# Two quarters of a small weight product moved behind the first up products

**Profile.** How to read it: one execution, slowest core, us unless ns; L and a number is a source line. 1 busy time by engine, 2 the same in 40 slices (tenths; PEclk the granted TensorE clock), 3 DMA queues, 4 the chain that set the end, 5 groups by cost and what they waited for, 6 DMA issues and landing times.

```text
span 490.7 us, 6468 instructions; the slowest of 8 cores (487.1 to 490.7 us)
## 1 busy us (share of the span) xinstructions
PE 479.7 (98%) x2524; PEld 404.3 (82%) x2524; DVE 313.5 (64%) x491; ACT 165.4 (34%) x264; POOL 61.3 (12%) x39
## 2 busy tenths in 40 slices
PE   6899999999999999999999999999999999999997
PEld 2478888888888888888888889998788887999997
DVE  1799989953645465364655789977785105586564
ACT  1352265453213222222142222433122130655441
POOL 0000000000000000000000002025131012384640
PEclk9899999999999999999999999999999999999999
DMA  8990164806420102402040201000000024355421
GB/s 213 304 325 25 58 190 127 228 20 180 143 87 24 63 0 61 155 0 68 20 163 9 85 1 60 1 1 0 1 0 1 1 86 173 130 171 215 168 91 43
DMA packets 27549, 45.30 MB, mean 92 GB/s; under 512 B 1536, under 2 KB 16384, under 8 KB 27264
## 3 DMA queue, kind: packets, MB, share of 16 engines
q1 hardware_dynamic: 27520, 44.90, 29.0%
HBM read 39.13 MB, written 5.77 MB: 91 GB/s over the span
## 4 chain that ended last, share of the span: by engine, by line
PE 90%; DVE 4%; DMA 3%; issue 1%; SPq 1%; ACT 0%; DVEq 0%
PE mix_pj L1228 9%; PE ffn_gate L509 6%; PE ffn_down L533 6%; PE ffn_gate L510 6%; PE ffn_lin L509 6%; PE ffn_down L534 6%; PE ffn_lin L510 6%; PE ffn_down L535 6%; PE ffn_lin L511 6%; PE ffn_gate L511 6%; PE mix_row L1228 3%; PE mix_lv L1311 3%; DMA ffn_wide<-in_ww 2%; PE ffn_down L470 2%; PE ffn_lin L918 2%; PE ffn_lin L917 2%
## 5 line engine op out<-in xcount | busy, mean ns | idle before, releaser
L712 DVE TENSOR_TENSOR x<-x,ffn_down 128x512 f32<-128x512 f32 x64 | 43.3, 685 | 21.0 <-PE ffn_down L535 20.5
L1228 PE MATMUL mix_pj<-xt,mix_w 128*128 128x256 f32 (+1 forms) x336 | 56.1, 320 | 0.0
L614 ACT ACTIVATE ffn_silu<-ffn_gate 128x512 f32<-128x512 f32 x32 | 19.1, 598 | 97.0 <-PE ffn_gate L511 97.0
L1228 PEld LDWEIGHTS mix_pj<-xt,mix_w 128*128 128x128 f32 x336 | 47.5, 190 | 3.9
L1212 POOL MEMSET mix_r<- 128x1024 f32 x2 | 1.8, 954 | 298.3 <-DVE x L712 298.3
L697 DVE TENSOR_TENSOR ffn_wide<-ffn_silu,ffn_lin 128x512 f32<-128x512 f32 x16 | 11.0, 686 | 31.9 <-issue 16.0
L1547 DVE TENSOR_TENSOR mix_r<-mix_r,mix_decay 64x256 f32<-64x256 f32 x32 | 18.4, 576 | 12.1 <-PE mix_lv L1311 11.4
L509 PE MATMUL ffn_gate<-xt,wb 128*128 128x512 f32 x64 | 25.4, 397 | 0.0
L533 PE MATMUL ffn_down<-ffn_wb,ffn_hid_hi 128*128 128x512 f32 x64 | 25.0, 391 | 0.0
L509 PE MATMUL ffn_gate<-xt,ffn_wb 128*128 128x512 f32 x64 | 25.0, 390 | 0.0
L510 PE MATMUL ffn_gate<-xt,wb 128*128 128x512 f32 x64 | 24.9, 389 | 0.0
(11 more groups left out here) (214 smaller groups left out, 1192.3 us busy)
## 6 DMA issues: line engine op xcount, KB each, us to landing
raw<-in_w1g SPq DMA_DIRECT2D x16, 512.0 KB, 5.1
raw<-in_w3g SPq DMA_DIRECT2D x16, 512.0 KB, 6.0
raw<-w2p SPq DMA_DIRECT2D x14, 512.0 KB, 6.3
ffn_fly<-in_w2t SPq DMA_DIRECT2D x4, 1024.0 KB, 8.9
w2p<-ffn_flown_out SPq DMA_DIRECT2D x8, 384.0 KB, 4.2
x<-in_x SPq DMA_DIRECT2D x4, 512.0 KB, 11.0
ffn_wide<-in_wxt SPq DMA_DIRECT2D x4, 256.0 KB, 6.7
ffn_wide<-in_ww SPq DMA_DIRECT2D x4, 256.0 KB, 8.0
```

Of the source, the lines that this page charges most:

```text
L614: nc.scalar.activation(silu[:, h, :], gate[h][:, :], ACT.Silu).then_inc(silu_done, 1)
L712: nc.vector.tensor_tensor(tile, tile, down[t][:, :], ALU.add).then_inc(added, 1)
L1228: last = nc.tensor.matmul(psum, lhs[a][:, kk, lcols], rhs[e][:, kk, rcols], start=(i == 0), stop=(i == len(steps) - 1))
```

**Starting point.**

| | before |
|---|---|
| median of 3 runs | 491.62 us (491.39 to 513.78) |
| the profiled execution | 492.69 us, span 490.7 us |
| TensorE busy | 479.7 us (98%) |
| VectorE, ScalarE busy | 313.5 us (64%), 165.4 us (34%) |
| granted clock of TensorE, mean | 0.997 (slowest core) |
| chain that ended last | 90% TensorE, 4% VectorE, 3% DMA |

**Computes.**

```python
def ffn(x):                                   # called on layernorm(x), twice
    hidden = silu(x @ W1.T) * (x @ W3.T)      # D = 512 -> H = 2048: the "up" products
    hidden = fwht(hidden)                     # Walsh-Hadamard transform over H
    return hidden @ W2.T                      # the "down" products

x = x + 0.5 * ffn(layernorm(x))
xn = layernorm(x, gamma, beta)
w = sigmoid((xn @ Wx) @ Ww + bw)              # decay
k, v, r = xn @ Wk, xn @ Wv, sigmoid(xn @ Wr)
x = x + scan(k, v, w, r) @ Wout
x = x + 0.5 * ffn(layernorm(x))
```

**Modification.** The loads of chunk 0 and of group 0 and 1 change places with those of Wx and Ww. On TensorE, two quarters of Wx @ Ww come ahead of the transposes of chunk 0, and two behind the up products of step 0. ScalarE and VectorE follow: the split of group 1's weights and the copies of the product come behind step 0's work.

```diff
-    LATE_SMALL = KD - 1
+    BEFORE_TURN = 2
+    BEFORE_UP = 2
@@ sync
             load_wx(0)
             load(had_sb[:, :], had, had_loaded)
-            load_wx(1)
             load_x(0)
             load(ident_sb[:, :], ident, ident_loaded)
+            load_wx(1)
+            load_ups(0)
+            load_x(1)
             load_wx(2)
-            load_ups(0)
+            load_ups(1)
             load_wx(3)
-            load_x(1)
             load_w2(0)
-            load_ups(1)
             load_w2(1)
@@ tensor
-            for k in range(LATE_SMALL):
+            for k in range(BEFORE_TURN):
                 small_products(k)
             pe.wait_ge(ident_loaded, 16)
             for j in range(TPC):
                 transposes(j, tr_bank[0][j], j + 1, transposed)
-            for k in range(LATE_SMALL, KD):
+            for k in range(BEFORE_TURN, BEFORE_UP):
                 small_products(k)
@@
                 if n == 0:
+                    for k in range(BEFORE_UP, KD):
+                        small_products(k)
                     for j in range(TPC):
 
                         pe.wait_ge(wxw_copied, j + 1)
@@ scalar
-            for m in range(KD):
-                act.wait_ge(wxw_done, m + 1)
-                nc.scalar.activation(wxw_sb[:, m, :], down[m][:, :], ACT.Copy).then_inc(wxw_copied, 1)
-            ups_high(1)
@@
                     if n == 0:
+                        ups_high(1)
+                        for m in range(KD):
+                            act.wait_ge(wxw_done, m + 1)
+                            nc.scalar.activation(wxw_sb[:, m, :], down[m][:, :], ACT.Copy).then_inc(wxw_copied, 1)
@@ vector
             normalize(statistics(1), 1)
-            up_low(1, 0)
-            up_low(1, 1)
@@
                         if (n, h) == (0, 1):
+                            up_low(1, 0)
+                            up_low(1, 1)
                             lows(1)
```

**After the run.** Change in run time: +1.2%.

The changed kernel is slower: 498.58 us as a median of 5 runs (496.91 to 517.09), and against the kernel before the ratio is 1.0123, 95% interval 1.009 to 1.0156. That is about 6 us, where 2.2 were predicted, and outside the predicted range. (In some executions of either kernel a few cores run at a lower clock throughout and the time is about 512 us or more; ratios leave these out.)

A forecast was written before the change was run, and what follows sets the result against it. TensorE (98% busy) was taken as the bound: the opening goes from 39.25 to 41.15 us, +1.9 us, with perhaps 0.5 us more for low clock, and the loss stays. Forecast 493.8 us, range 490.8 to 496.6.

The forecast's parts named there:

- The low clock: Second quarter: 5.40 us after an idle stretch, against 3.60 later; start of step 0's up products: perhaps 0.5 us more.
- the early tokens: Opening: first tokens come about 1.8 us earlier, last normalized tile at about 16.4, but transposes wait for the second quarter, about 17.8.
- idle 2 us ahead of the up products: Between transposes and step 0's up products: TensorE idles 2 us where it had the last quarter's products before.
- the loss stays to the end: Behind the opening: TensorE has nearly no slack, so the +1.9 us, perhaps 0.5 more, is not recovered.
- From the start of the transposes to the up products: Opening: 3.75 us, taken from the kernel before, so the up products start at about 21.6 us.
- The base of the sum: Opening of the kernel before: 39.25 us, with up products from 26.59 to 37.5 and the second chunk's transposes behind them.
- The second quarter's operands: Opening: now loaded behind the first tokens, there at about 12.4 us; TensorE idles some 3 us from about 9.5.
- the 1.9 us forecast: Opening, to the end of the second chunk's transposes: 41.15 us against 39.25, before the possible 0.5 us for low clock.
- The late copies and loads: Product copies beside the last quarter delay nothing much; next groups' loads, at 40 instead of 27 us, meet needs 20 us away.
- The way to a faster kernel that was named: Second quarter at 11 us, full clock, done by 14.5; up products at 19; kernel 490.9 us; no chance of its own.

**Why the prediction was wrong.**

The main cause first. TensorE sets the end of this kernel, and the change leaves it without operands twice in its first 22 us: it waits for the second of the four quarters of the product Wx @ Ww, whose data are now loaded behind the first tokens, and it waits between the transposes of the first tokens and the first up products, where the kernel before did its last quarter. On the median core that is 4.3 us of idle time instead of 0.5. The low clock that follows makes the same work take 31.5 us instead of 29.4. The transposes of the second chunk start at 40.6 instead of 34.3 us, and what lies behind them takes 453.2 to 454.8 us in the changed kernel and 453.2 to 454.5 in the one before. The changed kernel with its third quarter put back ahead of the first up products, and with the load of that quarter moved forward, had 2.2 us of idle time and a granted clock of 0.999 or 1.000 on every core in the traced execution, and took 493.05 us: 2.6 us were lost instead of 6.

- **Slower, and through these two waits.** The prediction said that the early tokens gain nothing, as TensorE would be held by the second quarter, that it would idle 2 us ahead of the up products, and that the loss stays to the end. That held. From the start of the transposes to the up products it reckoned 3.75 us, and 3.85 were measured on the slowest core.
- **The base of the sum was the step that failed first.** The prediction took the kernel before as 39.25 us at the end of the second chunk's transposes (37.5 at their start), from its slowest core in one execution. That core had waited 1.93 us for the operands of its third quarter, which then took 5.40 us. On the other seven cores that quarter waited 1.3 us at most and took about 3.7 us, and these transposes started at 33.9 to 35.8. The execution was not typical either: in others the kernel before took 490.4 to 491.6 us, and in this one 492.69. What one core of eight had lost before, the change spread to seven of eight. Between median cores it costs 6.3 us, not 1.9.
- **The low clock was mis-sized in the changed kernel.** For the second quarter the prediction had counted it, 5.40 us; five of the eight cores took 5.2 to 5.4 there and three 3.70. At the up products it was given 0.5 us. They took 12.6 us on the slowest core (22.87 to 35.49), and on six of the eight, where 10.9 were reckoned: 1.7 us. With both idle stretches filled by products of no use, the granted clock was 1.000 on all eight cores and the kernel took 494.86 us, 3.5 us of filler included. The page "TensorE: Matmul & The Clock Gate" of the Trainium skill, section "Part 1: The HAM clock gate", has the throttled clock as the default that activity releases, with 1.2 and 2.4 GHz as the two levels and about 427 ns from start to start at 512 columns at the lower one. The trace agrees: 0.43 us from start to start in the slow stretch, against 0.23 in the fast one.
- **The second quarter's operands came later.** 12.4 us was predicted; it started at 12.1 to 13.8 us across the cores, and at 13.79 on the slowest.
- **How the terms add up.** Between the two slowest cores the transposes of the second chunk start 5.0 us later (42.36 - 37.34), which is the 1.9 us forecast, 1.4 for the operands and 1.7 for the clock. Against the latest of the other seven cores of the kernel before (35.77) it is 6.6 us, and the 1.6 us more are the base that was too high.
- **The late copies and loads** were expected to cost nothing much, and no cost of theirs is seen: behind the second chunk's transposes the median core takes 453.3 us in both kernels.
- **The way to a faster kernel that was named,** a second quarter at 11 us and at full clock, did not come about: even without any low clock, on one core, the second quarter started at 12.50 and 4.0 us were lost.

What stays open: why the two idle stretches lower the clock on one core and not on another with much the same gap. Core 3 idled 1.48 us and core 1 3.17 us ahead of a second quarter of 3.70 us, core 0 idled 1.85 us and had one of 5.40. Open too is a wait of TensorE for ScalarE near 410 us, 0.9 us on the slowest core: three cores of the changed kernel have it and two of the kernel before, and it makes up the rest of the 5.9 us between the two slowest spans.

**What to carry to other kernels.**

When work that fills a wait is moved, ask what TensorE does in that wait afterwards, and whether the filler's operands are there: with the third quarter in the gap and its load moved forward the kernel lost 2.6 us (ratio 1.0053); with the quarter in the gap and its load left late it lost 6.7 us, and with all loads in their old order but two quarters still behind the up products 7.2 us. Read all cores before taking one as the base: the slowest core of a profiled execution can carry a loss that the median of the runs doesn't have. And price an idle stretch near the start at more than its length: here 3.8 us of idle time brought about 2 us of low clock with them.

**What the runs showed of the hardware.**

- Idle stretches of under 2 us were followed by a low clock on some cores. On the slowest core of the changed kernel TensorE resumed after 1.94 us of idle time, and 1.3 us later some 3 us at half clock began (granted 0.66 over 5.03 us, start to start 0.43 instead of 0.23 us). Core 0 had the same 1.94 us in the same place and no low clock behind it, but 5.40 us for the quarter that followed a gap of 1.85 us.
- In that trace the idle stretch itself reads 1.00 and the low clock comes with TensorE busy again, so the row to look at is the one after the gap. With the third quarter put between transposes and up products, its load left late, the stretch with the gap read 0.92 and the one behind it 0.51.
- Extra matmuls with no use, 3.5 us of them, made the kernel faster by about 2 us, by the traces and by the ratio to the kernel before (1.0088 against 1.0123, with intervals that overlap); with them the granted clock was 1.000 on all eight cores of the traced execution.
- The place of one small load counted: with the third quarter's 0.5 MB ahead of 2 MB of other loads its operands were there when the transposes ended, at 16.7 to 18.1 us; behind them they came at 19.7 to 21.3 us.
